# Grouping attention's output products in fours, and queueing the last expert's row load ahead of a signal

### Which function is being tuned?

```python
# first attention, per head of 32 channels, 1,024 queries x 1,024 keys
attn = q * scale @ k.T + rel_h[..., :, None] + rel_w[..., None, :]
x = x + softmax(attn) @ v @ proj_w.T + proj_b          # x was group-normed ahead of q, k, v
# second attention: the same without rel, behind a layer norm
t = t + softmax(q @ k.T / d ** 0.5) @ v @ w_proj + b_proj
# experts: top 2 of 8 by a softmax gate, weights renormalised
for e in range(8):
    out = out + tok_w[:, e:e+1] * (relu(xr @ w1[e].T + b1[e]) @ w2[e].T + b2[e])
t = t + out
```

### Which lines change?

Output products are made in groups of four, behind the third and the first pair, instead of two behind each pair; the second tile's maximum products of each pair are issued behind such a group instead of ahead of it. Which `prob` buffer a tile takes now alternates between even and odd heads. In SyncE's queue the wait and the signal `low_all` move from behind expert 6's row loads to behind expert 7's.

```diff
@@ -31,6 +31,11 @@
 REL = 2 * SIDE - 1
 SCALE = (HD ** -0.5, C ** -0.5)
 NP = 6
+
+
+BUFFER = ((0, 1, 2, 3, 4, 5, 0, 1), (2, 3, 0, 1, 4, 5, 2, 3))
+LAST_IN = tuple(tuple(next((d, n) for d, n in [(0, n) for n in range(s - 1, -1, -1)] + [(1, n) for n in range(TT - 1, -1, -1)]
+                           if BUFFER[(b - d) % 2][n] == BUFFER[b][s]) for s in range(TT)) for b in range(2))
 WQ = 3
 WN = HID // WQ
 WC = HC // WQ
@@ -569,6 +574,10 @@
                 with sp.Fori(begin, end) as n:
                     row = sp.value_load(table_i[0:1, bass.ds(n + (START + 1), 1)], min_val=0, max_val=2 * N)
                     load_x(sp.snap(n + 1), row)
+                if e == NE - 1:
+
+                    sp.wait_ge(y_st, begin * 64 + 128)
+                    sp.sem_inc(low_all, 1)
                 if e + 2 < NE:
 
                     sp.wait_ge(s_mm, end * HC + WC)
@@ -582,10 +591,6 @@
                     load_second(sp, e + 2, b, 2)
                     sp.wait_ge(y_free, end + 1)
                     load_biases(sp, e + 2, b)
-                if e == NE - 2:
-
-                    sp.wait_ge(y_st, end * 64 + 128)
-                    sp.sem_inc(low_all, 1)
             sp.wait_ge(y_st, end * 64 + 128)
             sp.sem_inc(y_all, 1)
             for tt in range(TT):
@@ -608,11 +613,11 @@
                         wait(pool, va_ok[L], h + 1 if n < 2 or last else h + 2)
                         pool.sem_inc(pool_in, 1)
                         if n == 1:
-                            pool.tensor_tensor(acc[b], prob[:, 0, :], prob[:, 1, :], ALU.add).then_inc(a_ok[L], 1)
+                            pool.tensor_tensor(acc[b], prob[:, BUFFER[b][0], :], prob[:, BUFFER[b][1], :], ALU.add).then_inc(a_ok[L], 1)
                         else:
                             pool.wait_ge(a_ok[L], ADDS[L] * h + n - 1)
                             pool.sem_inc(pool_in, 1)
-                            pool.tensor_tensor(acc[b], acc[b], prob[:, n % NP, :], ALU.add).then_inc(a_ok[L], 1)
+                            pool.tensor_tensor(acc[b], acc[b], prob[:, BUFFER[b][n], :], ALU.add).then_inc(a_ok[L], 1)
                     if not first:
                         multiply(h - 1, 1 - b)
 
@@ -768,10 +773,10 @@
                     if s == 0:
                         wait(pe, vs_ok[L], h)
                         pe.wait_ge(va_ok[L], h + 1)
-                    last = quarters(0, va[b][:, s, :], prob[:, s % NP, :], s == 0, s == TT - 1)
+                    last = quarters(0, va[b][:, s, :], prob[:, BUFFER[b][s], :], s == 0, s == TT - 1)
                     if s > adds:
 
-                        last = quarters(1, ones[:, 0:HD], prob[:, s % NP, :], False, False)
+                        last = quarters(1, ones[:, 0:HD], prob[:, BUFFER[b][s], :], False, False)
                     last.then_inc(pv_ok[L], 1)
 
                 def sums(h, b, adds):
@@ -781,18 +786,22 @@
                 def head(h, b, first=False, left=2):
                     adds = ADDS[L] if left else ADDS_LAST
                     for pair in range(TT // 2):
-                        for s in (2 * pair, 2 * pair + 1):
-                            scores(h, b, s)
+                        def maxima(s):
                             for later, qt in (MAXIMA_FIRST if first else MAXIMA)[s]:
                                 if left >= later:
                                     max_scores(h + later, b if later == 2 else 1 - b, qt)
-                        if pair > 0:
-                            for s in (2 * pair - 2, 2 * pair - 1):
+
+                        scores(h, b, 2 * pair)
+                        maxima(2 * pair)
+                        scores(h, b, 2 * pair + 1)
+                        if pair == 2:
+                            for s in range(TT // 2):
                                 out_product(h, b, s, adds)
-                        elif not first:
-                            for s in (TT - 2, TT - 1):
+                        elif pair == 0 and not first:
+                            for s in range(TT // 2, TT):
                                 out_product(h - 1, 1 - b, s, ADDS[L])
                             sums(h - 1, 1 - b, ADDS[L])
+                        maxima(2 * pair + 1)
 
                 def first_maxima(maxima):
                     for h, m in maxima:
@@ -1286,12 +1295,13 @@
                     for s in range(TT):
                         act.wait_ge(st_ok[L], TT * h + s + 1)
 
-                        if s >= NP or not first:
-                            last_h, last_s = (h, s - NP) if s >= NP else (h - 1, max(n for n in range(TT) if n % NP == s))
+                        back, last_s = LAST_IN[b][s]
+                        if back == 0 or not first:
+                            last_h = h - back
                             act.wait_ge(pv_ok[L], TT * last_h + last_s + 1)
                             if last_s <= ADDS[L]:
                                 act.wait_ge(a_ok[L], ADDS[L] * last_h + max(last_s, 1))
-                        act.activation(prob[:, s % NP, :], ps[:, 3 + 2 * (s % 2):5 + 2 * (s % 2), :].rearrange("p a b -> p (a b)"),
+                        act.activation(prob[:, BUFFER[b][s], :], ps[:, 3 + 2 * (s % 2):5 + 2 * (s % 2), :].rearrange("p a b -> p (a b)"),
                                        ACT.Exp).then_inc(p_ok[L], 1)
                         if s == 1 and not first:
                             keep_output(h - 1)
```

### What does the profiler show before the change?

The page is one execution under the profiler, slowest core; times in us unless marked ns, Lnnn a source line. Parts: engine busy times, 40 slices in busy tenths (PEclk is TensorE's granted clock), DMA queues, the critical chain, the costliest instruction groups (busy, mean ns, idle before and its releaser), DMA issues. The chain is left out here.

```text
span 945.7 us, 17499 instructions
## 1 busy us (share of the span) xinstructions
PE 874.0 (92%) x5629; PEld 666.7 (70%) x5629; DVE 573.6 (61%) x1071; ACT 388.6 (41%) x621; POOL 475.1 (50%) x383
## 2 busy tenths in 40 slices
PE   4998999999999899999999998989999999999960
PEld 3565667777775445666666645649999999999950
DVE  5336666767761625778778725626678667766214
ACT  0221345445455222455646561305446446545310
POOL 0000467767769220367667667184646656652033
PEclk9999999999999999999999998898999999999975
DMA  9249354435422030223334215731745654572035
GB/s 316 71 159 279 119 161 116 126 99 139 106 76 60 6 71 19 57 66 74 88 67 92 59 38 206 251 133 48 255 130 201 223 197 151 205 253 66 17 118 154
DMA packets 63065, 119.93 MB, mean 127 GB/s; under 512 B 13688, under 2 KB 46968, under 8 KB 62992
## 3 DMA queue, kind: packets, MB, share of 16 engines
q1 hardware_dynamic: 54416, 104.24, 36.6%
q10 hardware_dynamic: 6528, 8.49, 2.8%
q0 software_dynamic: 2048, 6.29, 2.1%
HBM read 66.82 MB, written 22.81 MB: 95 GB/s over the span
## 5 line engine op out<-in xcount | busy, mean ns | idle before, releaser
L1058 DVE TENSOR_REDUCE mhalf<-ps 128x1 f32<-128x512 f32 x384 | 243.8, 681 | 96.4 <-PE ps L741 92.6
L1294 ACT ACTIVATE prob<-ps 128x1024 f32<-128x1024 f32 x192 | 190.4, 1026 | 201.1 <-PE ps L762 97.2
L615 POOL TENSOR_TENSOR qf<-qf,prob 128x1024 f32<-128x1024 f32 x79 | 188.3, 2384 | 16.2 <-POOL qf L615 8.2
L741 PE MATMUL ps<-km,qm 96*128 96x512 f32 x384 | 144.0, 452 | 7.2 <-DVE mhalf L1058 6.0
L752 PE MATMUL ps<-qa,ka 97*128 97x512 f32 x384 | 145.9, 423 | 1.6 <-issue 1.3
L741 PEld LDWEIGHTS ps<-km,qm 96*128 96x128 f32 x384 | 112.9, 321 | 30.3 <-DVE mhalf L1058 13.2
L947 PE MATMUL ps<-w_hi,h 128*128 128x384 f32 x384 | 115.3, 341 | 0.6 <-DVE h L1214 0.6
L762 PE MATMUL ps<-prob,va 128*32 128x256 f32 x1536 | 107.5, 385 | 0.0
L676 POOL TENSOR_TENSOR w_lo<-w_raw,w_hi 128x384 fp32r<-128x384 f32 x96 | 104.5, 1117 | 0.0
L672 POOL CAST w_hi<-w_raw 128x384 fp32r<-128x384 f32 x96 | 51.4, 575 | 102.2 <-DMA w_raw<-in_w 102.2
L752 PEld LDWEIGHTS ps<-qa,ka 97*128 97x128 f32 x384 | 69.1, 190 | 47.2 <-ACT prob L1294 27.1
(11 more groups left out here) (152 smaller groups left out, 1341.0 us busy)
## 6 DMA issues: line engine op xcount, KB each, us to landing
w_raw<-in_w SPq DMA_DIRECT2D x48, 768.0 KB, 7.2
qa<-parts SPq DMA_DIRECT2D x72, 128.0 KB, 2.4
ka<-parts SPq DMA_DIRECT2D x72, 128.0 KB, 2.4
qb<-heads SPq DMA_DIRECT2D x12, 512.0 KB, 3.6
xs<-xs SPq DMA_DIRECT2D x9, 576.0 KB, 4.7
heads<-r_hi SPq DMA_DIRECT2D x6, 512.0 KB, 4.6
heads<-r_lo SPq DMA_DIRECT2D x6, 512.0 KB, 4.9
qm<-parts SPq DMA_DIRECT2D x24, 128.0 KB, 2.3
```

Of the source, the lines that this page charges most:

```text
L615: pool.tensor_tensor(acc[b], acc[b], prob[:, n % NP, :], ALU.add).then_inc(a_ok[L], 1)
L741: mm(ps[:, MAX_BANK[i], :], qm[b][0:kr, qt:N:TT], km[b][0:kr, half * HALF:(half + 1) * HALF], start=True, stop=True).then_inc(sm_ok[L], 1)
L1058: v.tensor_reduce(mhalf[:, b, qt, half:half + 1], ps[:, MAX_BANK[i], :], AX.X, ALU.max).then_inc(mx_ok[L], 1)
L1294: act.activation(prob[:, s % NP, :], ps[:, 3 + 2 * (s % 2):5 + 2 * (s % 2), :].rearrange("p a b -> p (a b)"), ACT.Exp).then_inc(p_ok[L], 1)
```

### What were the times without the change?

| what | value |
|---|---|
| device time, median of 3 runs | 947.74 us (947.31 to 954.31) |
| the profiled execution, its own time | 947.58 us |
| its span | 945.7 us |
| TensorE (PE) busy | 874.0 us, 92% |
| VectorE (DVE) busy | 573.6 us, 61% |
| ScalarE (ACT) busy | 388.6 us, 41% |
| GpSimd (POOL) busy | 475.1 us, 50% |
| mean granted TensorE clock | 0.974 |
| row maxima on VectorE (L1058) | 384 reductions, mean 681 ns |
| reciprocals on VectorE (L1068) | 96, mean 534 ns |
| exponentials on ScalarE (L1294) | 192, mean 1026 ns |
| start to start of successive 512-column products in a head (L752, L754, L741) | 0.23 us |

### What happened to the run time?

Slower: a run takes 2.0% more time than it did.

The changed kernel takes 968.21 us (967.72 to 968.65), the kernel before on the same chip 948.12 us: a ratio of 1.0199, 95% interval 1.0165 to 1.0233. It is 20 us slower, where 26 us less had been forecast. The profiled execution has a span of 966.3 us against 945.7 us, at about the same granted clock (0.979 against 0.974).

The account below looks back on a forecast made before the run. TensorE was taken to bound both attentions and to stand still for a load in the last chunk; 8 us (first attention), 8 us (second) and 10 us (end) sum to 26 us: 947.7 becomes 922 us, range 915 to 932.

Parts of the forecast that it names:

- What bounds the first attention: First attention: TensorE bounds it, a middle pair taking 4.04 us from start to start.
- The saved mode changes: First attention: changes between 128- and 32-column products halve to two a head, saving 0.76 us a head, 8 us counted.
- VectorE runs dry for some 1.5 us: Second attention, long group of 3.4 us: VectorE then sets the pace at about 14.2 us a head; 8 us saved.
- The strongest way to the other side: Both attentions: VectorE dry for whole long groups, 13 us lost against 10 won, 951 us; slower by over 1%: 0.02.
- The end of the kernel: Last expert's row load: issued some 20 us earlier, so 9.31 us wait and about 1 us slow clock go, 10 us.

### Why was the prediction wrong?

The time was forecast at 922 us and measured at 968 us. The main cause is that VectorE, which gets no maximum products while a group of four runs, is dry 5.8 us in every head of the second attention and then can't catch up, so that TensorE in turn waits for free banks. With VectorE's reductions cut to a quarter of their columns and nothing else changed, the changed kernel fell from 968.2 to 920.6 us, the kernel before by only 11.5 us (one execution each). Putting the maximum products behind the groups made it worse: that order alone, in the kernel before with its groups of two, took the time from 947.6 to 985.5 us.

**What bounds the first attention: right before, wrong after.** The forecast took TensorE as its bound in both kernels. That holds before: with the reductions cut to a quarter of their columns the head stayed at 17.48 us. After the change the same cut takes it from 18.14 to 17.03 us, so VectorE costs 1.11 us a head there. The idle time of VectorE, 2.5 us at the short group and 3.8 us at the long one, was not counted for this attention at all.

**The saved mode changes: right in kind, over-sized.** The forecast read 0.38 us out of a pair of tiles for the way from 128-column to 32-column products and back, and took halving these ways from four to two a head as 0.76 us a head. With the short reductions in both kernels the difference is 0.45 us (17.48 against 17.03) in the first attention and 0.34 us (14.25 against 13.91) in the second. For the old order the reading holds: a pair takes 4.04 us, and twelve products at the undisturbed 0.235 us and the two output products leave 0.36 us. What it did not look at is what follows the group. Two maximum products behind a group take 0.71 us from start to the next product's start (482.97 to 483.68 in the changed kernel), two scores 0.57 us (494.33 to 494.90, changed kernel with the maximum products ahead of the groups again), where 0.47 is the undisturbed pace. That adds 0.14 us to each way there and back, which makes 0.50 us instead of 0.36; four of the old less two of the new are 0.44 us, which is what the first attention shows. Why the second shows less was not tried. The Trainium skill, TensorEngine Tiling (Array Packing), Key Properties, says that a change of tiling mode drains TensorE. The traces fit that, with 0.24 to 0.41 us of idle weight load at every change.

**The step that failed: "VectorE runs dry for some 1.5 us".** The forecast gave VectorE 12.5 us of work a head in the second attention and 1.5 us dry, which let the head shrink from 15.08 to about 14.2 us. It saw the danger, but only at the long group and with VectorE still busy for about 2 us when it begins. In the second attention the measured dry times are 3.74 us at the long and 2.02 us at the short group, 5.8 us a head. What is left of the head, about 11.7 us (17.4 less 5.8), is VectorE's work and does not shrink, so the head is 17.4 us instead of the 14.2 forecast. The work itself was put rather too high than too low (the mean durations of the table before give 13.0 us); the dry time was short by 4.3 us. Two things make it so. No maximum products are issued while a group runs, and only three banks can hold them ahead, so that VectorE carries little work into a group. And a stretch between two groups holds eight reductions, 5.42 us where they ran one behind the other, for which TensorE needs only 3.7 us: it then waits for banks, and the stretches took 5.8 and 6.2 us. What TensorE saves at a change of mode it spends there: from 437 to 547 us its weight loads waited 19.7 us for reductions, against 1.7 us before. With the reductions cut short that wait is gone and the head falls to 13.91 us, which shows that the loss is VectorE's. That three banks are what limits its store of work is argued from the waits, not shown: no bank was free to try a fourth. The Trainium skill, Perfetto Trace Analysis, Optimization Strategy, reads a gap that repeats on an engine that should be full as a sign that there may be too little SBUF or PSUM for the next tile; the repeated gaps are here, on VectorE, within 0.02 us of 3.74 and 2.02 us in every head from 437 to 547 us, and their cause in that sense is as open as said.

**The strongest way to the other side was the right one, and its chance too small.** The forecast named a rival: VectorE dry for the whole length of the long group, 15.9 us a head in the second attention and 951 us in all. That is the mechanism that the traces show, with too small a size: it left out the short group, and the order. The chance of slower by over 1% was put at 0.02.

**How the loss divides.** With the maximum products ahead of the groups again the changed kernel took 954.3 us, so their place costs 14 us with groups of four. Moving SyncE's signal alone made the kernel before 939.2 us, so groups of four with the products ahead cost 954.3 − 939.2 = 15 us. The signal won 8 to 10 us. The sum, −9 + 15 + 14, is the 20 us measured. The 15 us are net of the mode changes saved, and of the 14 us TensorE's own part is at most 7 us (0.28 us a head for 24 heads); the rest is VectorE's. (These are differences of runs on different chips, where the kernel before took 947.6 to 948.7 us.)

**The end of the kernel: right in its gain.** The last expert's row load was forecast to be issued some 20 us earlier and to save 10 us: the 9.31 us wait and 1 us of slow clock behind it. It was issued 37 us earlier, which changes nothing, as the rows only have to be there in time. The wait is gone and the nine transposes take 1.15 instead of 2.18 us. With the signal moved alone the kernel took 8 us less by the medians and 10 by the ratio; in the changed kernel the way from the first gather to the end fell by 9.8 us.

### What carries over to other kernels?

When one engine's long run of work gives a second engine nothing, price the second engine's dry time for every such run, and ask how much work it can take in ahead (here the free banks) and how fast the stretch between two runs lets it catch up; its average share (61% busy here) doesn't show that. To group work for fewer mode changes is worth only the difference once both neighbours of the change are looked at, and what feeds another engine should be issued ahead of the long group, not behind it. An idle time ahead of a weight load is not yet a delay: compare the starts of the products on both sides. A cheap test is to cut the suspected engine's work short in both kernels: it separates what the new order saves from what it makes wait.

### What did the runs show of the hardware that was not expected?

What follows a group of 32-column products changes its price. Two maximum products behind it took 0.71 us to the next start, two scores 0.57 us, where both take 0.47 us undisturbed. Why they differ was not tried.

A reciprocal between two pairs of reductions cost less than its length. With one in between, a pair and its reciprocal came every 1.60 us; eight reductions without one ran at 0.68 us each, 1.36 us a pair. So a reciprocal of 0.54 us cost 0.24 us. Reductions behind a reciprocal took 1.22 us for two. Why the pace differs was not tried.

Weight loads for the maximum products take 0.31 us each when they stand alone, those of the scores 0.19 us, though both are 128 columns wide.

In all five profiled kernels with the signal moved, the seventh gather of the first round held GpSimd for 4.4 us instead of 0.95 us (944.03 in the changed kernel); before, all eight of that round took 0.94 to 0.99 us. The second round followed the stores by 1.27 us more than it had before (in the changed kernel 949.98 − 944.60 = 5.38 us from the first store's issue, against 929.53 − 925.42 = 4.11 us). The cause was not tried.
